# Layer norms before two attention layers, handled one token tile at a time instead of both at once

## What was changed

Every step of the two norms works on one tile: the variance is made right behind a tile's statistics, `rstd` is computed in two GpSimd instructions, each tile is normalised when its own `rstd` is there, and each transposition has its own bank (`psK`, `psV`), signal and copy. The convolved layer had a variance and an `rstd` per tile already. The numbers of `keep_clock` matmuls stay.

```diff
-            return signals("stats:2 aggr:2 vareps:1 rstd:1 normed:2 xT_ps:1", prefix, times)
+            return signals("stats:2 aggr:2 vareps:2 rstd:2 normed:2 xT_ps:2", prefix, times)
...
         def pe_norm_transposed(pe, n):
             for t in range(2):
                 pe.wait_ge(n.normed.sem, n.normed.at(t + 1))
-                last = nc.tensor.transpose(psK[:, t * P:(t + 1) * P], xn[:, t, :], ident)
-            last.then_inc(n.xT_ps.sem, 1)
+                nc.tensor.transpose(normbanks[t][:, 0:P], xn[:, t, :], ident).then_inc(n.xT_ps.sem, 1)
...
         def act_tokens(act, a):
-            act.wait_ge(a.n.xT_ps.sem, a.n.xT_ps.at(1))
-            nc.scalar.activation(xT, psK[:, 0:TOK], ACT.Copy).then_inc(a.s.xT.sem, 1)
+            for t in range(2):
+                act.wait_ge(a.n.xT_ps.sem, a.n.xT_ps.at(t + 1))
+                nc.scalar.activation(xT[:, t * P:(t + 1) * P], normbanks[t][:, 0:P], ACT.Copy).then_inc(a.s.xT.sem, 1)
...
-        normbanks = (psK, psQ)
+        normbanks = (psK, psV)
...
         def dve_norm(dve, n):
-            norm_apply(dve, n, 0, tile_of(x, 0), xn, n.xT_ps, 0)
+            for t in range(2):
+                dve.wait_ge(n.rstd.sem, n.rstd.at(t + 1))
+                nc.vector.tensor_scalar(xn[:, t, :], x[:, t, :], mv[:, t, 0:1], rstd[:, t, :], ALU.subtract, ALU.mult).then_inc(n.normed.sem, 1)
...
 # wide_pe (causal)
-            pe.wait_ge(a.s.xT.sem, a.s.xT.at(1))
+            pe.wait_ge(a.s.xT.sem, a.s.xT.at(2))
...
 # wide_dve (in front of the tempered layer) and experts_dve (in front of the causal layer)
             for t in range(2):
                 dve_residual_tile(dve, a, t)
-                dve_tile_moments(dve, a.s.res, E1.n, t)
-            dve_variances(dve, E1.n)
+                dve_tile_stats(dve, a.s.res, E1.n, t)
...
             for t in range(2):
                 dve_down_residual(dve, t)
-                dve_tile_moments(dve, c.res, causal.n, t)
-            dve_variances(dve, causal.n)
+                dve_tile_stats(dve, c.res, causal.n, t)
...
 # wide_pool (causal) and, with E1.n, the tempered layer
-            norm_rstd(pool, a.n, 0, a.n.normed, 0)
+            for t in range(2):
+                pool_tile_rstd(pool, a.n, t)
...
 # tempered_pe
-            for t in range(2):
-                pe.wait_ge(E1.n.normed.sem, E1.n.normed.at(t + 1))
-                nc.tensor.transpose(normbanks[t][:, 0:P], xn[:, t, :], ident).then_inc(E1.n.xT_ps.sem, 1)
+            pe_norm_transposed(pe, E1.n)
```

More of the change, by code:

```diff
@@ L498, in dve_tile_moments, with dve_tile_stats @@
             nc.vector.bn_aggr(mv[:, t, :], stats[:, t, :]).then_inc(n.aggr.sem, 1)
-        def dve_tile_stats(dve, a, n, t):
-            dve_tile_moments(dve, a.s.res, n, t)
+        def dve_tile_stats(dve, res, n, t):
+            dve_tile_moments(dve, res, n, t)
             dve.wait_ge(n.aggr.sem, n.aggr.at(t + 1))
             nc.vector.tensor_scalar(vareps[:, t, :], mv[:, t, 1:2], EPS, None, ALU.add).then_inc(n.vareps.sem, 1)
-        def dve_variances(dve, n):
-            dve.wait_ge(n.aggr.sem, n.aggr.at(2))
-            nc.vector.tensor_scalar(vareps[:], mv[:, :, 1:2], EPS, None, ALU.add).then_inc(n.vareps.sem, 1)
         def pool_tile_rstd(pool, n, t):
@@ L1265, in tempered_act @@
         def tempered_act(act):
-            for t in range(2):
-                act.wait_ge(E1.n.xT_ps.sem, E1.n.xT_ps.at(t + 1))
-                nc.scalar.activation(xT[:, t * P:(t + 1) * P], normbanks[t][:, 0:P], ACT.Copy).then_inc(E1.s.xT.sem, 1)
+            act_tokens(act, E1)
             for t in range(2):
@@ L1309, in tempered_dve @@
                 dve_residual_tile(dve, E2, t)
-                dve_tile_stats(dve, E2, fn, t)
+                dve_tile_stats(dve, E2.s.res, fn, t)
         def experts_pe(pe):
@@ L2236, in build @@
             "pack": "D", "scale": D ** -0.5, "exponents": shifted, "probs": probs, "n": norm_signals(),
-            "s": signals(f"xT:1 q_ps:{H // 2} q:{H} scores:{H} row_ps:1 row:1 cmask:{G} masked:{G} rowmax:{G} shift:{G} exp:{G} "
+            "s": signals(f"xT:2 q_ps:{H // 2} q:{H} scores:{H} row_ps:1 row:1 cmask:{G} masked:{G} rowmax:{G} shift:{G} exp:{G} "
                          f"v_ps:1 v:2 pT:{G} " + weighing), "tbank": (psT[0], psT[1], psK, psQ)})
@@ L2240, in build @@
             "pack": "E", "scale": DH ** -0.5, "exponents": shifted, "probs": probs,
-            "n": signals("stats:2 aggr:2 vareps:1 rstd:1 normed:2 xT_ps:2"),
+            "n": norm_signals(),
             "s": signals(f"xT:2 scores:{G} rowmax:{G} shift:{G} exp:{G}")})
@@ L2302, in _ @@
             loaded(pool, "E")
-            norm_rstd(pool, E1.n, 0, E1.n.normed, 0)
+            for t in range(2):
+                pool_tile_rstd(pool, E1.n, t)
             pool_plusbias(pool, E2, E1)
```

## The program it belongs to

```python
def _layernorm(x, axis=-1, eps=1e-05):
    m = jnp.mean(x, axis=axis, keepdims=True)
    v = jnp.var(x, axis=axis, keepdims=True)
    return (x - m) / jnp.sqrt(v + eps)
...
    x = x + _L0_ffn_ref(_layernorm(x, axis=-1), ...)
    x = x + _L1_attn_ref(_layernorm(x, axis=-1), L1_attn_Wkqv, L1_attn_bkqv, L1_attn_Wp, L1_attn_bp)   # causal
    x = x + _L1_xattn_ref(_layernorm(x, axis=-1), ctx_1024, ctx_1024, ...)                             # tempered
    x = x + _L1_ffn_ref(_layernorm(x, axis=-1), ...)                                                   # convolved
```

## The kernel as it stood

| what | value |
|---|---|
| median of 3 runs | 222.66 us |
| the profiled execution's own time | 222.21 us |
| its span on the slowest core (2) | 220.1 us |
| span of the other cores | 219.4 to 219.8 us |
| granted TensorE clock | 0.997 to 1.000 |
| TensorE busy (matmuls) | 208.6 us, 95% |
| VectorE, ScalarE, GpSimd busy | 151.7, 134.4, 109.8 us |
| causal norm: residual of tile 0, of tile 1 begins | 151.21, 152.30 us |
| causal norm: `rstd` on GpSimd | 153.51 us, for 0.69 us |
| tempered norm: residual of tile 0, of tile 1 begins | 175.65, 176.40 us |
| tempered norm: `rstd` on GpSimd | 177.55 us, for 0.70 us |
| tempered norm: first transposition's weight load, matmul | 178.79, 178.90 us |
| tempered norm: second transposition's weight load | 179.01 us |

### Profiler output for the unedited kernel

The page is one execution under the profiler, slowest core; times in us unless marked ns, Lnnn a source line. Parts: engine busy times, 40 slices in busy tenths (PEclk is TensorE's granted clock), DMA queues, the critical chain, the costliest instruction groups (busy, mean ns, idle before and its releaser), DMA issues.

```text
span 220.1 us, 9411 instructions; the slowest of 8 cores (219.4 to 220.1 us)
## 1 busy us (share of the span) xinstructions
PE 208.6 (95%) x4013; PEld 152.9 (69%) x4013; DVE 151.7 (69%) x437; ACT 134.4 (61%) x281; POOL 109.8 (50%) x143
## 2 busy tenths in 40 slices
PE   8899989999999999999989999999999899989994
PEld 6566757776777777777767767679677677756542
DVE  4566878876787776964977954795788239974754
ACT  3677777876888776956644644365467326582332
POOL 7468898898788798666468110200650024300200
PEclk9999999999999999999999999999999999999999
DMA  5931112212133223113112000000000000000000
GB/s 122 254 130 42 42 46 81 69 57 82 48 86 91 63 76 93 47 48 91 36 33 60 6 3 0 3 4 0 6 0 3 3 0 3 0 0 3 0 3 24
DMA packets 5657, 9.68 MB, mean 44 GB/s; under 512 B 624, under 2 KB 5104, under 8 KB 5616
## 3 DMA queue, kind: packets, MB, share of 16 engines
q1 hardware_dynamic: 5616, 9.08, 15.1%
HBM read 8.95 MB, written 0.13 MB: 41 GB/s over the span
## 4 chain that ended last, share of the span: by engine, by line
PE 80%; DVE 11%; ACT 4%; issue 3%; POOL 1%; DVEq 0%; ACTq 0%; POOLq 0%
PE psO L1813 14%; PE psS L1745 8%; PE psK L331 7%; PE psT L1762 7%; PE psK L340 6%; PE psV L331 6%; PE psT L1755 4%; PE psS L331 3%; PE psK L1695 2%; PE psO L340 2%; PE psO L440 2%; PE psT L331 2%; PE psS L615 2%; PE psQ L331 2%; DVE maxes L1530 2%
## 5 line engine op out<-in xcount | busy, mean ns | idle before, releaser
L1530 DVE TENSOR_REDUCE maxes<-psS 128x16 f32<-128x1024 f32 x31 | 37.8, 1219 | 16.6 <-PE psS L1745 15.0
L1745 PE MATMUL psS<-kx,qT 32*64 32x256 f32 x496 | 34.5, 385 | 0.1
L1762 PE MATMUL psT<-qx,kT 32*64 32x256 f32 x512 | 34.2, 376 | 0.1
L2066 POOL TENSOR_TENSOR qx<-qT,w_A 128x1024 f32<-128x1024 f32 x16 | 30.5, 1906 | 2.8 <-DVE maxes L1542 1.9
L2046 POOL TENSOR_TENSOR kx<-kT,w_A 128x1024 f32<-128x1024 f32 x14 | 26.5, 1893 | 8.6 <-ACT kT L1949 8.6
L1959 ACT ACTIVATE shifted<-psT 128x1024 f32<-128x1024 f32 x16 | 16.4, 1025 | 11.8 <-PE psT L1762 11.8
L1959 ACT ACTIVATE probs<-psT 128x1024 f32<-128x1024 f32 x16 | 16.4, 1023 | 11.5 <-PE psT L1762 11.4
L340 PE MATMUL psK<-ones 128*128 128x256 bf16 x159 | 20.5, 273 | 1.3 <-DVE tempered L761 0.8
L1813 PEld LDWEIGHTS psO<-vbd,shifted 128*64 128x64 f32 x512 | 16.3, 138 | 5.6 <-issue 5.6
L1813 PEld LDWEIGHTS psO<-vbd,probs 128*64 128x64 f32 x512 | 16.3, 138 | 5.1 <-issue 5.0
L1517 POOL TENSOR_TENSOR routerstd<-routevar,minus_half 128x2 f32<-128x2 f32 x7 | 5.1, 728 | 28.4 <-DVE routevar L1494 16.1
(11 more groups left out here) (394 smaller groups left out, 462.0 us busy)
## 6 DMA issues: line engine op xcount, KB each, us to landing
w_D<-weights_D SPq DMA_DIRECT2D x9, 237.0 KB, 2.7
w_F<-weights_F SPq DMA_DIRECT2D x6, 219.5 KB, 2.6
context<-ctx_T SPq DMA_DIRECT2D x2, 512.0 KB, 9.6
w_C<-weights_C SPq DMA_DIRECT2D x4, 209.5 KB, 2.5
x<-x_tiles SPq DMA_DIRECT2D x1, 640.0 KB, 8.7
w_E<-weights_E SPq DMA_DIRECT2D x3, 159.5 KB, 2.3
w_D<-weights_D SPq DMA_DIRECT2D x2, 237.5 KB, 2.8
w_C<-weights_C SPq DMA_DIRECT2D x2, 209.0 KB, 2.5
```

Source lines behind the costliest of these rows:

```text
L1530: nc.vector.tensor_reduce(maxes[:, k % 2, 2 * half:2 * half + 2, 0:2 * HG], scores[:, :].rearrange("p (g r m) -> p g r m", g=2, m=S), AX.X ...
L1745: last = nc.tensor.matmul(banks[g % 2][o:o + 64, n * 256:n * 256 + 256], qT4[rows_of(g), k % 4, batch(b)], kx2[rows_of(g), k % 2, :, batch ...
L1762: last = nc.tensor.matmul(psT[g % 2][64 * e:64 * e + 64, n * 256:n * 256 + 256], kT4[rows_of(g), k % 4, batch(2 * e + n)], qx2[rows_of(g), ...
L2066: nc.gpsimd.tensor_tensor(qx2[:, k % 2, :, :], bc(qT4[:, k % 4, :], 1, HG), bc(w("headmask"), 2, TOK), ALU.mult).then_inc(t.qx.sem, 1)
```

## Timing with the edit

Change in run time: -0.31%.

The kernel with the change took 221.93 us (median of 7 runs, 221.63 to 222.16) beside 222.66 us for the kernel before (7 runs, 222.2 to 222.83): a ratio of 0.9969, with a 95% interval of 0.9959 to 0.9979. That is 0.69 us of 222.66, with 0.47 to 0.91 us in the interval (the two medians are 0.73 us apart). In four of the executions behind this document the cores of one die ran at a lower granted clock and the execution took 241 to 260 us; they are left out of every time and ratio.

A forecast was written before the change was run, and what follows sets the result against it. It took the chain variance, power, application, transposition, copy to bound the kernel, ahead of a causal stage with TensorE nearly always busy. Causal norm 0.3 us and tempered norm 0 to 0.1 us made 0.35 us: 222.3 us, range 221.8 to 222.8.

The forecast's parts named there:

- the two cases: Whole kernel: a change within 0.3%, chance 0.78, and faster by over 0.3%, chance 0.15.
- VectorE's 0.26 us: Causal norm: VectorE's own share, 0.26 us, may limit the gain of 0.36 us, so 0.3 us was counted.
- the first term: Causal norm: tile 1's application no longer stands behind tile 0's, so the second transposition follows 0.26 us earlier.
- the split copy: Causal norm: copies pipeline, 0.28 us for a half instead of 0.38 us for the whole; 0.10 us gained.
- one term: Tempered norm: tile 1's application wins 0.3 us less 0.2 us, as tile 0's variance delays tile 1's residual.
- The fear of a loss behind the norm: Behind the causal norm: VectorE's chain of context, row term and mask swallows the gain; 222.9 us, slower given 0.07.
- The step that failed: Whole kernel: causal and tempered norm gains sum to 0.35 us, 0.16%, giving 222.3 us.
- the causal norm's two terms: Causal norm: 0.26 us from the earlier second transposition and 0.10 us from the split copy, 0.36 us together.

## Looking back

### Why the prediction was right in direction and range, and half the size

The kernel ended at 221.93 us beside 222.66 us; the ratio puts it 0.69 us or 0.31% (0.21 to 0.41%) below. The forecast was 222.3 us (221.8 to 222.8), 0.35 us below, with a chance of 0.78 for a change within 0.3% and 0.15 for more. The direction and the range held, the size was half of what came, and the measured 0.31% lies on the border of the two cases.

**The main cause.** The gain has two parts of about equal size. The norm in front of the causal layer takes 4.28 us from its first residual to the first projection instead of 4.62, on all 8 cores: 0.34 us. The rest, 0.3 to 0.4 us, is outside the span of the instructions: runs of before stand 2.06 to 2.19 us above the longest span of their cores, runs of the whole change 1.74 to 1.83 us. Neither half of the change has that (2.10 to 2.24 us), but the kernel before with nothing added except two idle VectorE instructions has it (1.76 to 1.84 us). So it isn't made by what the norms do; it goes with the length of VectorE's program, which the whole change brings to the same 565 recorded instructions as those two idle ones. By what means that length acts is not shown.

**The causal norm: right in what gains, wrong in what limits it.** The prediction took 0.26 us for tile 1's application no longer standing behind tile 0's, and 0.10 us for a copy in two halves. It took VectorE's 0.26 us as the possible limit and counted 0.3 us of the 0.36. With the causal norm by tile but one copy the stretch was 4.33 us, which makes 0.29 us for the first term; the split copy adds 0.05 us, half of what was counted, because the second half waits on ScalarE for the first, and both together take 0.45 us against 0.38 us for the whole. VectorE was not the limit: tile 1 is normalised over 0.5 us earlier than before, counted from the first residual (3.18 instead of 3.70 us), as its power also starts earlier and takes 0.61 us for one column instead of 0.69 us for two. The limit was the six filler matmuls (`keep_clock`) that TensorE runs ahead of the transpositions. Before, they were over 0.20 us ahead of the first transposition, which waited for tile 0's application, so the prediction was right that the first could not come much earlier. After, both tiles are ready when the fillers' weight loads end, 3.29 to 3.30 us behind the residual on every core, and both transpositions stand behind them, so the second comes 0.34 us earlier and not 0.5. With fewer fillers there some 0.2 us more might be had, an estimate: in the tempered norm, where tile 1 is what is waited for, its transposition's load follows 0.04 us behind its application, which would be 3.18 + 0.04 = 3.22 us instead of 3.42. No run tried it.

**The tempered norm: right in its time, low in one term.** The prediction gave it 0 to 0.1 us, because 26 filler matmuls stand ahead of the first transposition and VectorE has no gap for one more variance. The tempered norm's first query projection reads tile 0 alone. The stretch stayed at 3.94 to 3.95 us, and with this half alone the kernel took 222.44 us beside 222.34. Tile 1's residual came 0.94 us behind tile 0's instead of 0.75, as counted. Tile 1 was normalised 0.29 us earlier all the same (3.02 us behind the first residual instead of 3.31), where the prediction had 0.1 us; tile 0 lay normalised for 0.9 us before its transposition, so neither showed in the time. With three fillers fewer the stretch was 3.62 us on all 8 cores, which shows what held it; the kernel took 221.53 us beside 221.72 for the change on the same chip, a difference that the two intervals alone would not settle.

**The fear of a loss behind the norm did not come true.** The stretch behind the causal norm, where the chain of context, row term and mask could have swallowed the gain, is 19.83 us before and after.

**The step that failed** is the sum itself: "The sum is 0.35 us, 0.16%". It took the time of a run to be the chain within the span. That chain gave 0.34 us, and a second term, which no row of the span shows, gave as much again: 2.14 - 1.77 = 0.37 us outside the span when the whole change was compared a second time, at a ratio of 0.9965 (0.9953 to 0.9978). That 0.35 and 0.34 us agree so closely is partly luck: the causal norm's two terms add up to 0.36 us, were cut to 0.3 for a limit on VectorE that did not bind, and were filled up with 0.05 us for the tempered norm, which gave nothing.

What is not settled is why. With 563 or 564 VectorE instructions in the trace the time outside is 2.06 to 2.24 us, with 565 it is 1.74 to 1.84, with 569 it is 2.13 to 2.21: neither a limit nor a period of two or four. With 569, and in no other kernel here, each core also fetches one more block of code, of 8 KB, 1.60 to 1.65 us behind its last instruction, so the end of VectorE's program does lie near a boundary of such blocks; what this costs, and why 565 is the cheaper length, no run shows. GpSimd's length is excluded (two more there: 2.08 to 2.17 us). The Trainium skill, Runtime: NRT & Kernel Launch, section "Instruction fetch mechanics", says that an engine's instructions are streamed in blocks of 16 KiB, of 256 instructions each; of the profile's two instruction queues one moved 32 packets and 0.52 MB, or 16 KB each, in each of these kernels, which agrees, but the other moved 9 packets and 0.07 MB, or 8 KB each, which does not. The same page, section "The launch sequence", puts barriers between all engines and a resetting of semaphores behind a kernel's own instructions, which would be a place for such a term; no row here shows it.

### What to carry to other kernels

Splitting a chain by tile pays only as far as nothing else stands ahead of the tile that the next step waits for: filler matmuls sized for the old chain held the new one at the old time in one of these norms and kept a part of its gain in the other, so count them again with the split. Half a copy took 0.28 us and a whole one 0.38 us; here two halves gained 0.05 us against 0.29 us from the rest. With a gain of a few tenths of a microsecond, compare fixed stretches on every core, and look at the time outside the span before giving all of a measured difference to the edit: two instructions that do nothing moved that by 0.3 us.

### What the hardware showed that was not expected

The time outside the span fell from 2.1 to 1.8 us with exactly two more instructions on VectorE and was back at 2.1 to 2.2 us with six, and within a program it varied by little more than 0.1 us. The kernel before had the same 2.06 to 2.19 us on all the chips that it ran on, and the whole change its 1.74 to 1.83 us in both comparisons. With six more, a block of code of 8 KB was fetched behind the last instruction on every core, which happened in no other kernel. Against that, the span up to the first of these norms varied from 150.4 to 151.9 us over the cores of the kernels shown, while every stretch behind it that the edits left alone repeated within 0.03 us (the last one, to the end of the span, within 0.2 us).
